# The gate's rows centred before they are turned, their scale applied in the gate's operations

**Profiler page.** One profiled execution on the slowest core, in us unless ns is written; L12 is line 12 of the kernel. 1 busy time (PEld: TensorE's weight loads), 2 busy tenths in 40 slices (PEclk: granted clock), 3 DMA queues, 4 the chain that ended last, 5 costly groups with the idle time before them and its releaser, 6 DMA issues.

```text
span 244.8 us, 5967 instructions
## 1 busy us (share of the span) xinstructions
PE 222.4 (91%) x1994; PEld 179.6 (73%) x1994; DVE 172.6 (71%) x521; ACT 141.6 (58%) x573; POOL 75.8 (31%) x171
## 2 busy tenths in 40 slices
PE   7976979999999999999999999999777998999990
PEld 2745956977987797798779879978645587869980
DVE  2358388779878977987897798789554889513340
ACT  2157187657668875766786576678762743005630
POOL 4001133024421512442151244213216210175453
PEclk9999999999999999999999999999999999799997
DMA  4990040021003002100300120000000000153000
GB/s 133 328 288 9 0 110 3 0 67 44 24 1 107 0 21 55 52 21 0 107 0 21 42 65 21 0 1 3 21 3 21 1 4 21 44 146 94 17 31 27
DMA packets 14096, 11.97 MB, mean 49 GB/s; under 512 B 1461, under 2 KB 11496, under 8 KB 14080
## 3 DMA queue, kind: packets, MB, share of 16 engines
q1 hardware_dynamic: 12960, 9.97, 13.4%
q0 software_dynamic: 752, 1.64, 2.5%
q10 hardware_dynamic: 368, 0.16, 0.3%
HBM read 9.73 MB, written 2.15 MB: 49 GB/s over the span
## 4 chain that ended last, share of the span: by engine, by line
PE 45%; DVE 17%; issue 17%; POOL 6%; ACT 6%; SPq 4%; DMA 2%; POOLq 0%; DVEq 0%; ACTq 0%
PE m L946 10%; PE t_odd L964 4%; PE o_a L982 4%; ACT probs L479 3%; PE s_even L958 3%; PE m L950 3%; POOL rstd_b L348 3%; PE t_even L1347 3%; DVE probs L653 2%; DMA x_in<-in_x_dram 2%; PE m L993 2%; DVE low L641 2%; PE s_odd L1181 2%; PE t_even L1005 2%; DVE h_b L630 1%
## 5 line engine op out<-in xcount | busy, mean ns | idle before, releaser
L479 ACT ACTIVATE probs<-s_even,low 128x128 f32<-128x128 f32 x96 | 34.1, 376 | 11.0 <-DVE low L641 11.0
L479 ACT ACTIVATE probs<-s_odd,low 128x128 f32<-128x128 f32 x96 | 34.6, 401 | 0.0
L946 PE MATMUL m<-xc_t,wk 128*128 128x128 f32 x192 | 27.1, 284 | 1.2 <-DVE q L727 0.9
L946 PEld LDWEIGHTS m<-xc_t,wk 128*128 128x128 f32 x192 | 23.2, 191 | 5.1 <-issue 3.2
L653 DVE SCALAR_TENSOR_TENSOR probs<-probs,alpha,rsum 128x512 f32<-128x512 f32 x32 | 24.3, 761 | 1.1
L950 PE MATMUL m<-wv,xc_t 128*128 128x512 f32 x48 | 24.6, 594 | 0.0
L479 ACT ACTIVATION_READ_ACCUMULATOR probs<-s_odd,low 128x1 f32 x96 | 23.1, 240 | 0.0
L479 ACT ACTIVATION_READ_ACCUMULATOR probs<-s_even,low 128x1 f32 x96 | 20.6, 214 | 0.0
L958 PE MATMUL s_even<-k,q 64*128 64x128 f32 x128 | 18.4, 284 | 2.1 <-ACT probs L479 1.5
L958 PEld LDWEIGHTS s_even<-k,q 64*128 64x128 f32 x128 | 15.4, 187 | 5.2 <-issue 3.5
L964 PE MATMUL t_odd<-ident,probs 128*128 128x128 f32 x96 | 14.8, 276 | 4.2 <-DVE probs L653 3.5
(11 more groups left out here) (263 smaller groups left out, 552.8 us busy)
## 6 DMA issues: line engine op xcount, KB each, us to landing
w<-in_L_ffn_W_dram SPq DMA_DIRECT2D x16, 256.0 KB, 3.1
rows_dram<-rows_all SPq DMA_DIRECT2D x8, 128.0 KB, 1.7
wq<-in_L_xattn_Wq_dram SPq DMA_DIRECT2D x3, 256.0 KB, 5.6
wk<-in_L_xattn_Wk_dram SPq DMA_DIRECT2D x3, 256.0 KB, 6.0
wv<-in_L_xattn_Wv_dram SPq DMA_DIRECT2D x3, 256.0 KB, 6.7
x_in<-in_x_dram SPq DMA_DIRECT2D x8, 64.0 KB, 1.8
out_dram<-acc SPq DMA_DIRECT2D x2, 256.0 KB, 2.8
ctx_in<-in_ctx_dram SPq DMA_DIRECT2D x7, 64.0 KB, 1.9
```

Source lines behind the costliest of these rows:

```text
L479: last = nc.scalar.activation(probs[:, par, c, :], chunks(s_bank[par])[:, c, :], ACT.Exp, bias=low[:, par, c:c + 1], scale=-1.0, accum_out ...
L946: last = mm(chunks(bank)[:, c, :], w[:, c * P:(c + 1) * P], src, start=True, stop=True)
```

**Starting point.**

| | before |
|---|---|
| time, median of 3 runs (lowest to highest) | 246.87 us (246.35 to 247.63) |
| time of the profiled execution | 246.56 us |
| its span in the profile | 244.8 us |
| TensorE matmuls busy | 222.4 us (91%) |
| VectorE busy | 172.6 us (71%) |
| ScalarE busy | 141.6 us (58%) |
| GpSimd busy | 75.8 us (31%) |

**Reference program.**

```python
def _layernorm(x, axis=-1, eps=1e-05):
    m = jnp.mean(x, axis=axis, keepdims=True)
    v = jnp.var(x, axis=axis, keepdims=True)
    return (x - m) / jnp.sqrt(v + eps)
...
        router_logits = h @ Wg
        probs = jax.nn.softmax(router_logits, axis=1)
        best = jnp.argmax(probs, axis=1)
...
        gate = jnp.sum(probs * mask, axis=1)
...
        expert_out = dispatched @ We + be
        out = combine.reshape(n, E * cap) @ expert_out
...
    x = x + _L0_xattn_ref(_layernorm(x, axis=-1), ctx_1024, ...)
    x = x + _L0_ffn_ref(_layernorm(x, axis=-1), L0_ffn_Wg, L0_ffn_We, L0_ffn_be)
    x = x + _L1_xattn_ref(_layernorm(x, axis=-1), ctx_1024, ...)
    x = x + _L1_ffn_ref(_layernorm(x, axis=-1), L1_ffn_router_w, ...)
```

**Change tried.** The rows of x1 are only centred when h_b is written; the mean is all that this needs. The scale of a row is the same for all its columns and so passes through the turn and the product: y is the product of the centred rows, and it is multiplied by the scale where gate_choice reads it. The subtraction of the largest logit becomes subtract and multiply, and the addition of be becomes multiply and add. The scale is positive, so the largest logit stays the largest. The wait for the scale moves from the operation that writes h_b to the start of gate_choice, behind the two reductions for the first attention's scores.

```diff
+            def centred(dst, src, mv, mv_s, done, n):
+                dve.wait_ge(mv_s, both(n))
+                V.tensor_scalar(dst, src, mv[:, 0:1], None, ALU.subtract).then_inc(done, 1)
+
             def gate_choice(n, y):
...
-                V.tensor_scalar(lg[:, 0, :], y[:, D:D + E], gate[:, 0:1], None, ALU.subtract).then_inc(g_less, 1)
-                V.tensor_tensor(ybe[:, :], y[:, 0:D], be_b[:, :], ALU.add).then_inc(y_s, 1)
+                V.tensor_scalar(lg[:, 0, :], y[:, D:D + E], gate[:, 0:1], rstd_b[:, 1:2], ALU.subtract,
+                                ALU.mult).then_inc(g_less, 1)
+                V.scalar_tensor_tensor(out=ybe[:, :], in0=y[:, 0:D], scalar=rstd_b[:, 1:2], in1=be_b[:, :],
+                                       op0=ALU.mult, op1=ALU.add).then_inc(y_s, 1)
...
                 if b:
-                    normed(h_b[:, :], x1[:, :], mv_b, rstd_b, b_rstd, b_h, nB)
+                    centred(h_b[:, :], x1[:, :], mv_b, b_mv, b_h, nB)
                 lowest(d1_mm, d1_low, *before_d1(k, c, d2_exp, dl_exp), nA)
                 if b:
+                    dve.wait_ge(b_rstd, both(nB))
                     gate_choice(nB, o_b[:, P:P + D + E])
...
-            normed(h_b[:, :], x1[:, :], mv_b, rstd_b, b_rstd, b_h, NT)
+            centred(h_b[:, :], x1[:, :], mv_b, b_mv, b_h, NT)
+            dve.wait_ge(b_rstd, both(NT))
             gate_choice(NT, o_a[:, 0:D + E])
```

**Outcome.** The edit saved 1.0% of the run time.

The change takes the kernel to 244.47 us (median, 243.59 to 247.34) against 246.95 us for the kernel before in the same rounds. The ratio is 0.990, with a 95% interval of 0.9871 to 0.9928: between 1.8 and 3.2 us less.

The account below looks back on a forecast made before the run. The prediction took a chain of single waits, once per tile, with h_b waiting for GpSimd's power, to bound the kernel. Its terms, 2.4 + 0.3 - 0.1 = 2.6 us, gave 244.2 us, range 243.2 to 246.1.

Parts of the forecast that it names:

- The wait stands on the path of every tile and is passed on whole: TensorE's weight-load wait for h_b, behind GpSimd's power: removing it gains 0.34 us in each of seven tiles, 2.4 us.
- The shorter operation on h_b counts for nothing by itself: Centring h_b, even at its present 0.47 us, ends by about 115.87 us; TensorE's projections bound the gain at 0.34 us.
- The scale is ready before the gate needs it: Scale ready at 115.80 us, ahead of the first gate operation, so its wait there should be free.
- The wide gate operations are paid in the shadow: Wider ybe, 0.28 to 0.35 us, adds 0.07 per tile, in the shadow of TensorE's turns except in the last tile.
- The last tile, 0.3 us: In the last tile 0.44 us of VectorE idling goes; 0.3 is counted, since other work lies around it.
- The way to the other side, GpSimd's power holding up the centring: Centring beside GpSimd's power is held up and the pair ends no earlier: nothing gained, about 247.5 us; no separate chance.

**Why the prediction was right, and where its terms were off.**

The main cause is the wait for GpSimd's power, which makes the scale, ahead of the turn, TensorE's transpose of h_b. The change takes that wait off the path and saves 0.37 us in most tiles. With that wait alone put back, and everything else of the change kept, the kernel took 247.79 us against 247.39 for the kernel before (ratio 1.0011, interval 0.9993 to 1.0029), and VectorE idled 0.44 us ahead of h_b in every tile again. With the scale delayed by 0.44 us, through three more small additions on GpSimd, the kernel before got 0.43 us longer per tile (250.59 us in all). The changed kernel, with its scale delayed by 0.49 us in the same way, did not (21.16 us per tile, 244.35 us).

**The wait stands on the path of every tile and is passed on whole.** Right. The forecast was 0.34 us for each of seven tiles, 2.4 in sum. From the first statistics of x1 to the eighth, the profiles gave 2.33 us: 0.37 in most tiles, 0.41 in the first interval, 0.32 in the second and 0.11 in the last. The 0.34 was read from the idle time of TensorE's weight loads. The copy of the turned rows, one step later, came 0.38 us earlier counted from TensorE's first query load (1.30 us instead of 1.68), since the turn now runs without a gap behind the query matmuls, 0.27 us instead of 0.33. That is closer to what the spacing gained than the idle time of the weight load is.

**The shorter operation on h_b counts for nothing by itself.** The forecast kept 0.47 us for it and let TensorE bound the gain. The operation fell to 0.27 us; but with the wait put back the same single operation took 0.47 us again, ending 0.08 us after GpSimd's residual addition beside it (116.19 against 116.11 in one tile), and the spacing was 21.53 us as before the change. What made it short was its earlier place, and the shortness was worth nothing there: at 0.47 us it would have ended at 113.73 us in the tile shown (an estimate from its start at 113.26), and the turn's weight load, behind TensorE's own loads, came at 113.87.

**The scale is ready before the gate needs it.** Right: ready at 113.74 us and used at 115.66 in the tile shown. Delaying it by 0.49 us cost the changed kernel nothing. The added wait is not quite free, though: the gate's first operation starts 0.10 us behind the end of TensorE's product in the loop (115.35 to 115.45), and 0.03 us behind it in the kernel before (117.79 to 117.82). The loop absorbs that: with the first wait put back and this one kept, its spacing was 21.53 us, as in the kernel before.

**The wide gate operations are paid in the shadow.** Right for the loop: with the wait put back and the wide operations kept, its spacing equals that of the kernel before. The term was under-sized, though. ybe went from 0.28 to 0.34 us as forecast, and the subtraction of the largest logit from 0.23 to 0.28, which was not counted. In the seventh tile, whose step stands behind the loop, VectorE's gate starts 0.36 us later against TensorE's product than in the loop (a wait of 1.09 us instead of 0.73), and so it does in all four kernels with a wait for the scale ahead of that gate; in the two without one, the kernel before and the same with a later scale, it doesn't. That fits the last interval, which gained only 0.11 us, and which was 0.27 us longer than before with the wait put back (21.23 against 20.96); no run took the delay away. Where it comes from stays open.

**The last tile, 0.3 us.** Under-sized at its gate: with the last tile alone left as it was before, the next residual sum behind its statistics of x1 came 0.58 us later (6.32 us against 5.74). But the forecast said nothing of the tail behind it, where TensorE's clock took 1.15 us back in this pair of profiles: granted 0.67 and then 0.50 from 185 to 189 us, 1.2 GHz for the last of it, after four microseconds in which TensorE had been busy for 2.90. The kernel before was busy for the same 2.90 us there and kept its clock; it had its fall at 211 to 215 us, and the stretch around that, from the last residual sum to the last sum of output rows, was only 0.42 us longer than with the change (38.85 against 38.43). From the second attention's residual sum (x3) of the seventh tile to the last sum of output rows, the change so lost 0.7 us (54.54 against 53.81). The Trainium skill says that a gate lets TensorE's clock through at one of two levels, by how busy the engine has lately been (TensorE: Matmul & The Clock Gate, "What's actually happening"). The trace agrees on the levels, as the stretches that lie wholly in a fall are granted 0.50; that busyness chose the place of the fall it does not show, with 2.90 us in both kernels.

**The way to the other side, GpSimd's power holding up the centring.** It did not come about. The centring ran at 113.26 to 113.53 us, inside the power's 112.87 to 113.74, in 0.27 us, and the power took 0.87 us as before. Still, there is such an effect: with the wait put back, VectorE's centring was longer beside a 128x128 addition of GpSimd (0.47 us against 0.29 in the last tile, which has none). The Trainium skill says that VectorE in its two-port modes and GpSimd share a pair of memory ports, which the one that issues first holds for its whole instruction while the other is fully blocked (SBUF — State Buffer, "Who interferes with whom"). The trace is in keeping with that for the addition, behind which the operation ended by 0.08 us (116.11 and 116.19); it is not for the power, in which the operation ran unhindered. In which mode the centring ran, no run shows.

The terms together: 2.33 and 0.58 gained, 0.7 lost again, make 2.2 us in the pair of profiles without the start; 2.48 us is the difference of the medians, and 2.6 was forecast (from 246.87 us that gives 244.3, put down as 244.2). The cause and its size per tile were right by reasoning. That the sum came so close was partly luck: in the pair of profiles the under-sized last tile and the unforeseen clock offset each other.

**What to carry to other kernels.**

Look for an operation that waits for two results of which its reader needs only one at once. A scale per row passes through a transpose and a product, so it can be applied on the far side, where another wait (here TensorE's product) hides its latency. To price such a wait before the change, delay the late result on purpose: if the time per tile grows by the delay, as 0.43 us did for 0.44 here, the wait is worth its whole length, up to what the next engine's own work bounds. A shorter instruction is worth nothing where its reader no longer waits for it.

**What was not expected of the hardware.**

TensorE's clock fell at another place. In the four profiles of kernels that apply the scale in the gate's operations (in one of them in seven tiles of eight), it fell between 185 and 195 us, and the distance between the last two residual sums was 16.02 to 16.19 us. In the two without, it fell after 210 us, and the distance was 14.94 and 14.96. One stretch of the kernel with the wait put back, whose tiles were as slow as before (the stretch, its length, busy us and instructions of PE, PEld, DVE, ACT and POOL, the granted clock, DMA share and GB/s):

```profile
190.00:192.00 2.00, 2.00 (x11) 1.27 (x10) 1.46 (x5) 0.41 (x2) 1.32 (x4) 0.50 0.00 0
```

So the early fall also occurs where the tiles are not shorter, and where the last tile is left as before. But there is one profile of each kernel, and the clock differs between executions of the same one: its mean ran from 0.969 to 0.997 in ten executions of the changed kernel, and from 0.976 to 0.993 in fifteen of the kernel before. Between the execution with the highest clock and the profiled one lie 0.16 us in the changed kernel (0.997 against 0.989) and 0.95 us with the wait put back (0.997 against 0.990). So it is not shown that the change moved the fall, nor what the fall costs in the median; both stay open.

GpSimd's power of one column took 0.87 us when it started beside VectorE's scaling with two inputs, 0.54 to 0.55 us when three small additions ahead of it moved its start past the scaling's end, and 0.55 us in the first tile, which has no such scaling beside it. So a later start cost less than its length: 0.93 us of additions delayed the scale by 0.44 in the kernel before.
